# Spreading the softmax reciprocals over the heads: 32 full-width products, or a split, a turn and 8 single-pass products

### Which function is being tuned?

```python
logits = einsum('bhqd,bhkd->bhqk', q, k) / sqrt(DH)      # H = 16 heads, DH = 64
logits = where(mask, -inf, logits)                       # causal, window 128
lse = logsumexp(logits, -1)
denom_log = logaddexp(lse, attn_sink)
attn = exp(logits - denom_log)
y = einsum('bhqk,bhkd->bhqd', attn, v)
x = x + (y @ proj_w + proj_b)
```

### What was edited?

The reciprocal is taken as three BF16 pieces. A float32 whose low half is dropped is a BF16; `pieces` is a view of the high halves of `rinv`, and VectorE subtracts each piece from what it was taken from, twice, which leaves the next one. A new tail step, `turn_r`, multiplies the 3 x 16 columns of pieces by the identity, so that they lie as 48 rows x 128 queries in PSUM, and ScalarE copies them to SBUF as BF16 (`rinvT`). The spread is then, for each of 8 blocks of 128 partitions, one BF16 product of a constant 48 x 128 table of zeros and ones with `rinvT`; the three pieces add up in PSUM. `turn_r` stands in the frame where the spread stood, and the spread in the next one. The tables add 1024 BF16 columns to `masks`.

```diff
@@ tables
+PIECES = 3
+B_SEL = B_BASE + E
+B_END = B_SEL + H // 2 * P
+    pair, column = np.arange(H // 2 * P)[None, :] // P, np.arange(H // 2 * P)[None, :] % P
+    owner = 8 * (pair // 4) + 4 * (pair % 4 // 2) + 2 * (column // DH) + pair % 2
+    masks += [(query < PIECES * H) * (query % H == owner)]
@@ the plan
+               turn_r=(0.2, 1.0), turn_p0=(0.65, 1.5), ...
+            if ffn:
+                steps[4 * lt + 6].append((0, "turn_r", lt))
             for half in range(self.halves):
-                steps[4 * lt + (6 if ffn else 7)].append((0, "spread", self.halves * lt + half))
+                steps[4 * lt + 7].append((0, "spread", self.halves * lt + half))
@@ TensorE, tail_step
-                    if kind == "spread":
+                    if kind == "turn_r":
                         pe.wait_ge(*S.at("rinv_ready", tile + 1))
+                        last = pe.matmul(misc[0:PIECES * H, 0:P], pieces[:, lt % 2, :, :].rearrange("p a h -> p (a h)"),
+                                         mk[:, B_ID:B_ID + P], start=True, stop=True)
+                    elif kind == "spread":
                         if L.ffn:
+                            pe.wait_ge(*S.at("rinvT_ready", tile + 1))
                             for n in range(4):
-                                for side in range(2):
-                                    h = 8 * half + 4 * (n // 2) + 2 * side + n % 2
-                                    last = pe.matmul(misc[DH * side:DH * side + DH, n * P:(n + 1) * P],
-                                                     rinv[:, lt % 2, h:h + 1].broadcast_to([P, DH]), ident,
-                                                     start=True, stop=True)
+                                at = B_SEL + (4 * half + n) * P
+                                last = pe.matmul(misc[:, n * P:(n + 1) * P], mk[0:PIECES * H, at:at + P], rinvT[:, :],
+                                                 start=True, stop=True)
@@ VectorE, normaliser
-                        dve.reciprocal(rinv[:, lt % 2, :], denom[:, lt % 2, :]).then_inc(S["rinv_ready"], 1)
+                        dve.reciprocal(rinv[:, lt % 2, 0, :], denom[:, lt % 2, :]).then_inc(S["inverse"], 1)
+                        for n in range(1, PIECES):
+                            dve.wait_ge(*S.at("inverse" if n == 1 else "remainder", tile + 1))
+                            dve.tensor_tensor(rinv[:, lt % 2, n, :], rinv[:, lt % 2, n - 1, :], pieces[:, lt % 2, n - 1, :],
+                                              ALU.subtract).then_inc(S["remainder" if n == 1 else "rinv_ready"], 1)
@@ ScalarE, tail_step
+                    if kind == "turn_r":
+                        act.wait_ge(*S.at("misc_full", use + 1))
+                        act.activation(rinvT[:, :], misc[0:PIECES * H, 0:P], ACT.Copy).then_inc(S["rinvT_ready"], 1)
```

More of the change, by code:

```diff
@@ L94 @@
 B_BASE = B_ONE + P
-B_END = B_BASE + E
+PIECES = 3
+B_SEL = B_BASE + E
+B_END = B_SEL + H // 2 * P
 def shape_constants():
@@ L160 @@
     stats=(2, 2), moments=(2, 2), pow_ready=(2, 1), rstd=(1, 1), xn_ready=(2, 0), normed=(2, 2), xT_ready=(1, 1),
-    misc_full=(28, 11), rot_ready=(0, 4), sine_ready=(5, 0), cosine_ready=(5, 0), swapped0=(40, 0), swapped1=(40, 0), swapped2=(40, 0), swapped3=(40, 0),
+    misc_full=(30, 11), rot_ready=(0, 4), sine_ready=(5, 0), cosine_ready=(5, 0), swapped0=(40, 0), swapped1=(40, 0), swapped2=(40, 0), swapped3=(40, 0),
     q_ready=(4, 1), kT_ready=(0, 1), k_ready=(1, 4),
@@ L164 @@
     pT_full=(8, 8), pT_ready=(8, 8), pT1_ready=(4, 4), yraw_ready=(8, 2), y_full=(0, 2), sink_diff=(2, 2), sink_shift=(2, 2),
-    sink_exp=(2, 2), denom=(2, 2), inverse=(0, 2), rinv_ready=(2, 2), null_step=(0, 2), yT_ready=(4, 2), vz_zero=(0, 1),
+    sink_exp=(2, 2), denom=(2, 2), inverse=(2, 2), remainder=(2, 0), rinvT_ready=(2, 0), rinv_ready=(2, 2), null_step=(0, 2), yT_ready=(4, 2), vz_zero=(0, 1),
     base_ready=(1, 0), x1_ready=(2, 2), square_ready=(2, 0), rms_step=(2, 0), h2_ready=(2, 0), h2T_ready=(2, 0),
@@ L182 @@
 HOLD_US = dict(turn_x=(0.6, 1.0), rope=(1.6, 3.0), value=(0.6, 2.5), null=(0.4, 0.8), weigh=(1.0, 1.0), result=(0.3, 16.5),
-               turn_p0=(0.65, 1.5), turn_p1=(0.65, 4.0), spread=(0.7, 2.0), project=(2.0, 1.0), turn_h=(0.4, 2.0),
+               turn_r=(0.2, 1.0), turn_p0=(0.65, 1.5), turn_p1=(0.65, 4.0), spread=(0.7, 2.0), project=(2.0, 1.0), turn_h=(0.4, 2.0),
                gate=(0.3, 0.8), place=(0.3, 0.8))
@@ L314, in freed_by @@
             return "null_ready", 2 * b + arg + 1
+        if kind == "turn_r":
+            return "rinvT_ready", 4 * k + arg + 1
         if kind == "spread":
@@ L389, in build @@
         denom = sb("denom", [P, 2, H])
-        rinv = sb("rinv", [P, 2, H])
+        rinv = sb("rinv", [P, 2, PIECES, H])
+        pieces = rinv[:, :, :, :].rearrange("p s a h -> p (s a h)").bitcast(BF16)\
+            .rearrange("p (s a h two) -> p s a h two", s=2, a=PIECES, two=2)[:, :, :, :, 1]
+        rinvT = sb("rinvT", [PIECES * H, P], BF16)
         rinv_wide = sb("rinv_wide", [P, 2, H, VD])
@@ L715, in tail_step @@
                     side_free(use)
-                    if kind == "spread":
+                    if kind == "turn_r":
                         pe.wait_ge(*S.at("rinv_ready", tile + 1))
+                        last = pe.matmul(misc[0:PIECES * H, 0:P], pieces[:, lt % 2, :, :].rearrange("p a h -> p (a h)"),
+                                         mk[:, B_ID:B_ID + P], start=True, stop=True)
+                    elif kind == "spread":
                         if L.ffn:
+                            pe.wait_ge(*S.at("rinvT_ready", tile + 1))
                             for n in range(4):
-                                for side in range(2):
-                                    h = 8 * half + 4 * (n // 2) + 2 * side + n % 2
-                                    last = pe.matmul(misc[DH * side:DH * side + DH, n * P:(n + 1) * P],
-                                                     rinv[:, lt % 2, h:h + 1].broadcast_to([P, DH]), ident,
-                                                     start=True, stop=True)
+                                at = B_SEL + (4 * half + n) * P
+                                last = pe.matmul(misc[:, n * P:(n + 1) * P], mk[0:PIECES * H, at:at + P], rinvT[:, :],
+                                                 start=True, stop=True)
                         else:
+                            pe.wait_ge(*S.at("rinv_ready", tile + 1))
                             for n, rows in enumerate((rinv_wide, sexp_wide)):
@@ L1108, in normaliser @@
                     dve.wait_ge(*S.at("denom", tile + 1))
-                    dve.reciprocal(rinv[:, lt % 2, :], denom[:, lt % 2, :]).then_inc(S["inverse"], 1)
+                    dve.reciprocal(rinv[:, lt % 2, 0, :], denom[:, lt % 2, :]).then_inc(S["inverse"], 1)
                     dve.wait_ge(*S.at("inverse", tile + 1))
                     dve.tensor_copy(rinv_wide[:, lt % 2, :, :].rearrange("p (h g) d -> p h g d", g=G),
-                                    rinv[:, lt % 2, :].rearrange("p (g h) -> p h g", g=G).unsqueeze(3).broadcast_to([P, 4, G, VD]))\
+                                    rinv[:, lt % 2, 0, :].rearrange("p (g h) -> p h g", g=G).unsqueeze(3).broadcast_to([P, 4, G, VD]))\
                         .then_inc(S["rinv_ready"], 1)
@@ L1394, in tail_step @@
                     tile = 4 * k + lt
-                    if kind == "project" and L.ffn:
+                    if kind == "turn_r":
+                        act.wait_ge(*S.at("misc_full", use + 1))
+                        act.activation(rinvT[:, :], misc[0:PIECES * H, 0:P], ACT.Copy).then_inc(S["rinvT_ready"], 1)
+                    elif kind == "project" and L.ffn:
                         act.wait_ge(*S.at("x1_ready", tile + 1))
```

### What did one profiled run look like?

How to read it: one execution, slowest core, us unless ns; L and a number is a source line. 1 busy time by engine, 2 the same in 40 slices (tenths; PEclk the granted TensorE clock), 3 DMA queues, 4 the chain that set the end, 5 groups by cost and what they waited for, 6 DMA issues and landing times.

```text
span 1292.3 us, 25355 instructions
## 1 busy us (share of the span) xinstructions
PE 1021.6 (79%) x7834; PEld 731.3 (57%) x7834; DVE 824.0 (64%) x2020; ACT 559.6 (43%) x2140; POOL 602.6 (47%) x762
## 2 busy tenths in 40 slices
PE   2799999998638773499999986999999988288760
PEld 1577666676426662355555654666676666266550
DVE  4788888886414341377777766888988875234334
ACT  0455565556312220155555551655555665132210
POOL 1434555553426777332333303245655553437772
PEclk9899999999959997599999997999999999689995
DMA  8122222110023330100000001122331110133324
GB/s 255 50 91 76 87 86 80 56 59 19 20 53 97 101 95 12 52 31 17 18 17 1 2 2 65 54 76 90 105 104 50 48 36 18 35 85 96 93 59 162
DMA packets 86239, 82.53 MB, mean 64 GB/s; under 512 B 15951, under 2 KB 66792, under 8 KB 86112
## 3 DMA queue, kind: packets, MB, share of 16 engines
q1 hardware_dynamic: 69376, 60.61, 15.4%
q0 software_dynamic: 10240, 17.35, 4.0%
q10 hardware_dynamic: 6496, 2.95, 0.9%
HBM read 39.22 MB, written 24.91 MB: 50 GB/s over the span
## 4 chain that ended last, share of the span: by engine, by line
PE 57%; DVE 12%; issue 9%; SPq 6%; POOL 6%; DMA 5%; ACT 3%; POOLq 2%; DVEq 0%; ACTq 0%
PE ps L813 10%; PE ps L768 7%; PE ps L830 7%; PE ps L700 6%; PE ps L795 6%; PE ps L734 4%; SPq L654 3%; PE ps L722 3%; SPq L648 3%; POOL answers L1623 3%; PE ps L760 3%; ACT prob L1359 2%; PE ps L841 2%; DVE shift L1080 2%; PE ps L907 2%
## 5 line engine op out<-in xcount | busy, mean ns | idle before, releaser
L1359 ACT ACTIVATE prob<-ps,shift 128x128 f32<-128x128 f32 (+1 forms) x768 | 311.8, 421 | 116.6 <-DVE shift L1080 115.5
L1623 POOL DMA_INDIRECT answers<-yraw,qT x192 | 187.8, 978 | 111.4 <-DVE yraw L1295 59.5
L1080 DVE TENSOR_REDUCE shift<-ps 128x4 f32<-128x512 f32 (+1 forms) x192 | 182.6, 951 | 50.5 <-PE ps L768 24.1
L813 PE MATMUL ps<-tb,prob 128*128 128x128 f32 x1152 | 169.5, 283 | 0.1
L1085 DVE COPY pT<-ps 128x512 f32<-128x512 f32 x192 | 131.7, 686 | 46.2 <-PE ps L813 46.0
L1359 ACT ACTIVATION_READ_ACCUMULATOR prob<-ps,shift 128x1 f32 x768 | 158.5, 206 | 0.0
L813 PEld LDWEIGHTS ps<-tb,prob 128*128 128x128 f32 x1152 | 122.1, 141 | 63.6 <-issue 59.8
L1573 POOL DMA_INDIRECT routed<-row_out,row_at x128 | 129.1, 1009 | 24.3 <-issue 21.1
L830 PE MATMUL ps<-pT,v 128*64 128x256 f32 x768 | 111.1, 395 | 11.5 <-issue 8.8
L768 PE MATMUL ps<-keyT,qT 64*128 64x256 f32 (+1 forms) x1024 | 119.4, 352 | 0.0
L1386 ACT ACTIVATE yraw<-ps 128x256 f32<-128x256 f32 x128 | 49.1, 383 | 151.4 <-PE ps L830 151.4
(11 more groups left out here) (155 smaller groups left out, 1774.2 us busy)
## 6 DMA issues: line engine op xcount, KB each, us to landing
swapped<-rot_b SPq DMA_DIRECT2D x160, 128.0 KB, 2.1
qT<-routed SPq DMA_DIRECT2D x192, 68.0 KB
shared<-in_w_up SPq DMA_DIRECT2D x32, 256.0 KB
shared<-in_w_down SPq DMA_DIRECT2D x32, 128.0 KB
swapped<-answers SPq DMA_DIRECT2D x8, 512.0 KB, 3.6
shared<-answers SPq DMA_DIRECT2D x8, 512.0 KB, 6.8
answers<-yraw,qT POOLq DMA_INDIRECT x192, 2.2
routed<-nothing ACTq DMA_DIRECT2D x1, 2244.0 KB, 10.3
```

The source lines that it names most:

```text
L813: last = pe.transpose(ps[:, BANK_SIDE + bank, h * P:(h + 1) * P], prob[:, s % 4, h, c * P:(c + 1) * P], ident)
L1080: dve.tensor_reduce(shift[:, lt % 2, 4 * g:4 * g + 4], score_view(L, s, lt), AX.X, ALU.max, negate=True)\
L1359: last = act.activation(prob[:, s % 4, h, 0:keys(lt)], score_view(L, s, lt)[:, h, :], ACT.Exp, bias=shift[:, lt % 2, one:one + 1], accum_o ...
L1623: pool.indirect_dma_start(answers, bass.IndirectOffsetOnAxis(rows_in[:, g % XSLOTS, b, R_ID:R_ID + 1].bitcast(U32), 0), ey[:, g % YSLOTS, ...
```

### How fast was the old version?

| | |
|---|---|
| time, median of 3 runs (range) | 1303.11 us (1300.45 to 1304.42) |
| span of the profiled execution | 1292.3 us |
| PE busy | 1021.6 us (79%), 7834 instructions |
| DVE busy | 824.0 us (64%), 2020 instructions |
| ACT busy | 559.6 us (43%), 2140 instructions |
| POOL busy | 602.6 us (47%), 762 instructions |
| chain that ended last, by engine | PE 57%, DVE 12%, issue 9%, SPq 6%, POOL 6%, DMA 5%, ACT 3% |
| chain, line L722 (the spread) | 3% |
| DMA in the first of 40 slices of the span | 255 GB/s |

### What did the forecast say?

It took TensorE to bound the two FFN attention stages, VectorE close behind. From 1303 us it took 29 saved on the chain, added 4 for VectorE and 1 for the larger table load: 1279 us, range 1263 to 1296.

### What happened to the run time?

Slower: a run takes 3.3% more time than it did.

The changed kernel takes 1344.84 us (median of 4 runs, 1342.74 to 1351.08) against 1302.26 us of the kernel before: a ratio of 1.0327, 95% interval 1.0299 to 1.0355, or 42.6 us more. It is slower; I had forecast 1279 us.

What follows compares the result with a forecast made beforehand.

Steps and rivals of the forecast that it cites:

- Of the 39 us on the chain about 29: Two FFN attention stages: the spread holds about 39 us of the chain, of which about 29 us would be saved.
- Nine products at 55 ns: TensorE, per tile: nine added half-width products cost 0.50 us against 1.90 removed, saving 1.4 us, 45 us in all.
- VectorE as the next limit: VectorE, per tile: two dependent operations of 0.37 us, up to 24 us of work; 4 us taken off the gain.
- ScalarE's round trip: ScalarE: one 48-row copy, about 0.4 us, after its step's exponentials; covered because the spread comes one step later.
- The strongest way to the other side: VectorE's longer normaliser delays ScalarE's exponentials, added bank use stalls TensorE: 1.7 us lost per tile, 1312 us; slower 0.07.

### Why was the prediction wrong?

The forecast was 1279 us, a gain of 24; the kernel lost 42.6.

The main cause of the loss is the place of the new turn in the ring of four PSUM banks. The turn is the product that lays the pieces of the reciprocals as 48 rows in PSUM; its bank comes free when ScalarE has copied them to SBUF. ScalarE does that only behind its exponentials of the frame and two other copies: in one frame the product starts at 141.23 us and the copy ends at 145.16, 3.9 us later, where the plan reckons with 1.0. The plan passes this very bank to the first transposes of the next sequence, and TensorE stands still for up to 1.6 us, ten times, 15.6 us in all. In the frame at 141 us the stop comes on top of two others just before it, and in four of the five such frames of the first stage TensorE's granted clock falls to 0.50, 1.2 GHz, for some microseconds; in the fifth, at 104 us, where only a stop of 0.67 us goes before, it stays at 1.00. With plan, banks and the turn's product kept, and only ScalarE's copy and the waits for it left out (the spread then multiplies a constant table and the reciprocals are not applied), the kernel took 1316.73 us in place of 1344.84: 28 of the 42.6 us. With nothing changed but the hold that the plan assumes for this bank, 3.0 us for 1.0, it took 1325.64 us, which is 19 of them.

The expected gain went another way, and that is the second half of the miss.

- *"Of the 39 us on the chain about 29" would be saved.* This step failed. With the eight light products alone, in the old plan, the two stages hold 43 us less work by a rough split of their length. But that kernel took 1315.07 us against 1302.79: 12 us slower, with 21 us more idle time and 38 us more lost to the clock. The full products stood in front of a wait for ScalarE, in the frame that also places the tokens with their experts: before the change TensorE already stopped there 11 times for ScalarE's copy (h2T), 9.9 us in all. Without the full products that wait grows to 18.8 us over the span, and the next products run at 1.2 GHz. The chain named the spread as its link, but in these frames a second chain, through ScalarE's exponentials and copies, ended later; I had even quoted it at 101.6 us, and yet took the chain's share as savings.
- *Nine products at 55 ns, 45 us saved on TensorE.* This term was mis-sized: the nine are busy 0.98 us a tile and not 0.50, and with them the busy time of spread and turn falls from 64.7 to 31.2 us, 33.5 us less.
- *The clock.* The forecast had no term for it, as the stretch read showed 1.00. The changed kernel loses 31 us more to the clock in the two stages, by the sum over windows of 2 us (24, if only TensorE's busy time is counted). Where the work stands counts for more here than how much there is: with the full products put back one frame later the loss stayed (56.7 us), and with the same products put back as useless filler in the old frame it fell to 29.5 us and the kernel was 16 us faster than that one, although it did more. The Trainium skill, "TensorE: Matmul & The Clock Gate", section "HAM oscillation — how this bites in real kernels", tells of a kernel whose waits for DMA between bursts of products let the clock be throttled, so that each burst starts slow. The trace agrees, though the waits are for other engines and not one long wait: in the frame at 140 us there are three stops of 0.45, 1.49 and 1.56 us, with a few small products between them, and the clock falls within the third.
- *VectorE as the next limit, 4 us off the gain for two more operations of 0.37 us.* This did no harm: the two subtractions take 0.17 us each, and with them and the later spread, but without the turn, the kernel took 1307.11 us, 8 us less than with the light products alone.
- *ScalarE's round trip "should be covered".* For the spread it is: no wait of it for the turned pieces shows. For the bank it isn't, and that was the costly half. I looked at who needs the data, not at who needs the buffer.
- *The strongest way to the other side, 1312 us*, had TensorE waiting for ScalarE through the added bank use, and that is the main cause, but it blamed VectorE's longer normaliser, and its price left out the clock: waits and clock together took 82 us in the two stages, 2.6 us a tile in place of 1.7.

What stays open: in the kernel whose turn's bank is free at once, the waits of the placing frame for VectorE's copies and rotations that free its banks (21.3 us) and those of the projection for the divided values (14.0 us) remain as in the changed kernel. How much of its 15 us over the kernel before is their order in the plan and how much the clock was not split further; without the turn's product and its bank 9.6 us of them are gone.

### What carries over to other kernels?

Before counting work on the bounding engine as saved, look at what follows it: if the next instruction waits for another engine that ends at a fixed time, the saved time turns into idle time, and on TensorE it turned into a lower clock too (12 us slower here with 43 us less work). A new step in a ring of buffers costs what its slowest reader's queue costs, not what its copy costs (3.9 us here for a copy of 0.28 us); read from the trace how long it holds its buffer, tell the planner that, and see who gets the buffer next. In these runs work on TensorE was worth most in front of its waits: the frame in which it stopped twice was the place to move work to, not from.

### What I had not expected of the hardware

More work made TensorE's stages faster: the kernel before makes 32 recorded products of 59 ns in a tile where the lighter one makes 8, and is 12 us faster. In the crowded frame of the kernel before, two stops of 0.63 and 1.02 us, with 16 recorded products between them, leave the clock at 1.00; in the lighter one, stops of 0.35 and 1.65 us, with four products between them, do not: the clock falls to 0.50 at about 101.8 us, inside the second stop, and stays there for about 7 us.
